# Attention: the events of a unit in a newly written order, and two buffers for the copied result

## The edit

The list of events was worked out from the number of fills that follow each group of scores, in rising order of fills. It is now written out word by word, and the fills of a pair come in another order: `f0.14` is fill 14 of pair 0 (an odd number is the second head of the pair), `s` scores, `v` a product, `V11` the last product of the unit before, `take1` and `out1` those of the second half of the unit before, and `max` a word of its own, which waits for the last fill of its pair. In the old list, of a full slot, it read `s0 f0.0 f0.1 shift1 s1 f0.2 f0.3 f0.4 V11 take1 f0.5 f0.6 s2 ...`, `out1` stood at group 5, `out0` at group 9, `shift0` at group 13, and each max right behind fill 17 of its pair. The copied result gets a buffer for each half.

```diff
-FILLS_PER_GROUP = [2, 5, 1, 1, 3, 0, 3, 0, 4, 1, 2, 1, 2, 2, 2, 1, 2, 2, 2, 0]
-assert sum(FILLS_PER_GROUP) == 2 * PAIR_FILLS
-EXTRA = {0: ["shift_own"], 1: ["prev"], 5: ["out_prev"], 9: ["out_now"], 13: ["shift 0"]}
+ORDER = (
+    "f0.14 f0.17 shift1 f0.11 s0 f0.12 f0.1 s1 f0.15 V11 take1 f0.8 f0.9 s2 s3 f0.0 f0.16 f0.4 v0 f0.10 s4 s5 f0.7 "
+    "f0.5 v1 f0.2 s6 f0.13 s7 v2 f0.6 f0.3 s8 f1.2 v3 take0 f1.17 s9 s10 f1.10 f1.6 v4 v5 max0 f1.0 f1.3 s11 f1.1 "
+    "s12 v6 f1.13 f1.8 s13 f1.9 v7 shift0 s14 f1.7 s15 f1.11 f1.16 v8 f1.14 s16 s17 f1.5 f1.12 v9 f1.15 s18 f1.4 "
+    "max1 out1 v10 out0 s19").split()
...
+def full_events():
+
+    ev = []
+    for word in ORDER:
+        name, number = word.rstrip("0123456789."), word.lstrip("shiftmaxoutkevV")
+        if name == "f":
+            ev.append(("fill", 1) + tuple(int(n) for n in number.split(".")))
+        elif name == "s":
+            ev.append(("scores", int(number)))
+        elif name in ("v", "V"):
+            ev.append(("pv", int(number), int(name == "V")))
+        elif name == "max":
+            ev.append(("max", int(number)))
+        else:
+            ev.append((name, int(number), int(number)))
+    return ev
+
+
+def part_of(e):
+
+    if e[0] in ("fill", "max") or e[:2] == ("shift", 0):
+        return "m"
+    return "p" if e[0] in ("pv", "take", "out") and e[2] else "s"
 
 
 def slot_events(kind):
 
...
+    return [e for e in full_events() if part_of(e) in kind]
...
-        ot = sb("ot", [P, QC])
+        ot = [sb(f"ot{c}", [P, QC]) for c in range(NQC)]
...
-                    if (pair, f) == (0, 0):
+                    if n == [x[0] for x in ev].index("fill"):
                         pe.wait_ge(stack_loaded[nxt], turn(ahead) * (STACK_DMAS * 16) + STACK_DMAS * 16)
...
-                        mm = pe.transpose(bank[:, t * P:(t + 1) * P], ot[:, t * P:(t + 1) * P], ident[:, :])
+                        mm = pe.transpose(bank[:, t * P:(t + 1) * P], ot[e[1]][:, t * P:(t + 1) * P], ident[:, :])
...
-                    act.copy(ot[:, :], p_out[:, :]).then_inc(s["out_taken"], 1)
+                    act.copy(ot[e[1]][:, :], p_out[:, :]).then_inc(s["out_taken"], 1)
...
-                    dve.wait_ge(s["fill_used"], ring_place(ev, n - 1, u))
+                    last_fill = max(i for i in range(n) if ev[i][0] == "fill" and ev[i][2] == pair)
+                    dve.wait_ge(s["fill_used"], ring_place(ev, last_fill, u))
```

More of the change, by code:

```diff
@@ L398 @@
 PAIR_FILLS = 2 * len(FILLS)
-ROTATED = 0
 LOAD_GROUP = 2
-FILLS_PER_GROUP = [2, 5, 1, 1, 3, 0, 3, 0, 4, 1, 2, 1, 2, 2, 2, 1, 2, 2, 2, 0]
-assert sum(FILLS_PER_GROUP) == 2 * PAIR_FILLS
-EXTRA = {0: ["shift_own"], 1: ["prev"], 5: ["out_prev"], 9: ["out_now"], 13: ["shift 0"]}
-def slot_events(kind):
[L408 to L453, removed]
@@ L456 @@
+def part_of(e):
+    if e[0] in ("fill", "max") or e[:2] == ("shift", 0):
+        return "m"
+    return "p" if e[0] in ("pv", "take", "out") and e[2] else "s"
+def slot_events(kind):
+    return [e for e in full_events() if part_of(e) in kind]
+assert len(ORDER) == 2 * PAIR_FILLS + NG + len(STEPS) + 2 * 4
+assert [e[1] for e in full_events() if e[0] == "scores"] == list(range(NG))
 RING = 3
@@ L468, in ring_bank @@
     full = [x for x in slot_events(FULL) if in_ring(x)]
-    return (third + (full.index(e) if e in full else e[3] - ROTATED)) % RING
+    return (third + (full.index(e))) % RING
 assert sum(map(in_ring, slot_events(FULL))) % RING == 1
```

## The program it belongs to

```python
qkv = hidden_states @ W_attn + b_attn
...
scores = jnp.einsum('bhqd,bhkd->bhqk', q, k) / jnp.sqrt(jnp.float32(D))
causal = cols <= rows
scores = jnp.where(causal, scores, jnp.float32(MASKED_BIAS))
scores = scores + alibi * m
probs = jax.nn.softmax(scores, axis=-1)
attn = jnp.einsum('bhqk,bhkd->bhqd', probs, v)
...
out = attn @ W_proj + b_proj
```

## Where the time went without the edit

| | us |
|---|---|
| median of 3 runs | 1284.74 (1283.96 to 1285.37) |
| the profiled execution | 1285.09 |
| its span | 1283.0 |
| PE busy in the span | 1151.5 (90%) |
| DVE busy | 854.2 (67%) |
| ACT busy | 570.3 (44%) |
| GpSimd busy | 252.5 (20%) |

### One profiled run, no edit

How to read it: one execution, slowest core, us unless ns; L and a number is a source line. 1 busy time by engine, 2 the same in 40 slices (tenths; PEclk the granted TensorE clock), 3 DMA queues, 4 the chain that set the end, 5 groups by cost and what they waited for, 6 DMA issues and landing times. The chain is left out here.

```text
span 1283.0 us, 31967 instructions
## 1 busy us (share of the span) xinstructions
PE 1151.5 (90%) x13584; PEld 706.5 (55%) x13584; DVE 854.2 (67%) x1741; ACT 570.3 (44%) x857; POOL 252.5 (20%) x433
## 2 busy tenths in 40 slices
PE   5979999989999998879999959995999999879998
PEld 2624344434443433456677533443888888856665
DVE  7488888889888886266233465896666666654432
ACT  3417778777778777630333126442111111112221
POOL 4410010010010010302576101234222222400000
PEclk9959999999999999999999969996999999989999
DMA  4501211122211110331433300002000000000000
GB/s 143 75 8 17 41 33 30 31 30 41 47 31 32 30 31 4 126 109 30 146 103 95 148 1 0 1 1 83 4 4 4 4 5 4 4 2 1 16 17 33
DMA packets 33720, 50.20 MB, mean 39 GB/s; under 512 B 11979, under 2 KB 22059, under 8 KB 32811
## 3 DMA queue, kind: packets, MB, share of 16 engines
q1 hardware_dynamic: 29067, 36.87, 12.8%
q0 software_dynamic: 3744, 10.23, 2.5%
q10 hardware_dynamic: 768, 1.05, 0.2%
HBM read 23.94 MB, written 9.31 MB: 26 GB/s over the span
## 5 line engine op out<-in xcount | busy, mean ns | idle before, releaser
L670 DVE TENSOR_REDUCE at_block_max<-at_p_ring 128x4 f32<-128x512 f32 x576 | 360.6, 685 | 49.5 <-PE at_p_ring L572 36.0
L647 ACT ACTIVATE at_probs<-at_p_score,abias 128x1024 f32<-128x1024 f32 (+2 forms) x320 | 317.8, 1029 | 88.7 <-PE at_p_score L598 45.6
L572 PE MATMUL at_p_ring<-kt,qt 64*128 64x128 bf16 (+3 forms) x1152 | 185.4, 283 | 10.6 <-DVE at_block_max L670 6.3
L621 PE MATMUL at_p_out<-at_probs,at_vs 128*32 128x512 f32 (+3 forms) x1536 | 165.3, 502 | 0.6 <-ACT at_probs L647 0.6
L598 PE MATMUL at_p_score<-qt,kt 64*128 64x512 bf16 (+3 forms) x768 | 151.6, 332 | 14.4 <-ACT at_probs L647 10.2
L572 PEld LDWEIGHTS at_p_ring<-kt,qt 64*128 64x128 bf16 x1152 | 70.8, 96 | 107.5 <-DVE at_block_max L670 84.3
L598 PEld LDWEIGHTS at_p_score<-qt,kt 64*128 64x128 bf16 x768 | 41.8, 94 | 87.9 <-ACT at_probs L647 63.8
L713 POOL TENSOR_TENSOR at_shift<-shift,at_row_max 128x16 f32<-128x16 f32 x32 | 7.1, 221 | 388.5 <-DVE at_row_max L676 388.5
L2099 ACT COPY rc_ta<-rc_bank 128x256 f32<-128x256 f32 x32 | 10.4, 375 | 149.5 <-PE rc_bank L1853 149.5
L606 PE MATMUL at_p_score<-key_mask,mask_rows 64*128 64x64 bf16 (+1 forms) x768 | 69.1, 201 | 0.0
L2247 PE MATMUL fi_p_in<-fi_xt,w_in 128*128 128x512 f32 x128 | 62.2, 609 | 0.7 <-ACT fi_xt L2285 0.7
(11 more groups left out here) (347 smaller groups left out, 2136.5 us busy)
## 6 DMA issues: line engine op xcount, KB each, us to landing
qt<-qparts SPq DMA_DIRECT2D x96, 64.0 KB, 2.5
kt<-kparts SPq DMA_DIRECT2D x96, 64.0 KB, 2.5
rows<-moe_chosen SPq DMA_DIRECT2D x4, 1024.0 KB, 4.8
w_routed<-in_w_routed_dram SPq DMA_DIRECT2D x1, 2816.0 KB
x<-in_x_dram SPq DMA_DIRECT2D x4, 512.0 KB, 9.3
moe_table<-rows SPq DMA_DIRECT2D x4, 512.0 KB, 2.7
out_dram<-x SPq DMA_DIRECT2D x4, 512.0 KB, 2.9
w_down<-in_w_down_dram SPq DMA_DIRECT2D x1, 1408.0 KB
```

The source lines that it names most:

```text
L572: mm = pe.matmul(bank[:, col:col + nb * P], qt[nxt][h * ROWS:(h + 1) * ROWS, pair, t * P:(t + 1) * P], kt[nxt][h * ROWS:(h + 1) * ROWS, pa ...
L621: mm = pe.matmul(p_out[32 * h:32 * h + 32, left(k):QC], vs[(now - e[2]) % BUFS][:, key, h, :], probs[g % PROBS][:, h % 2, at:at + w], star ...
L647: act.activation(probs[g % PROBS][:, :, 0:len(pairs) * w], p_score[g % 2][:, :, 0:len(pairs) * w], ACT.Exp, bias=abias[:, c * TPB + key:c ...
L670: dve.tensor_reduce(dst, src, AX.X, ALU.max).then_inc(s["fill_used"], 1)
```

## Timing with the edit

The edit saved 2.2% of the run time.

| | before | after |
|---|---|---|
| median, us | 1285.05 (1283.96 to 1286.22, 4 runs) | 1256.28 (1254.52 to 1257.95, 4 runs) |
| span of the profiled execution, us | 1283.0 | 1252.6 |
| DVE busy in the span, us | 854.2 | 850.5 |
| PE busy in the span, us | 1151.5 | 1140.3 |

The ratio of the times is 0.9776 (95% interval 0.9756 to 0.9796), 28.8 us less. The number of instructions is the same, 31967 in both, so what went is waiting.

A forecast was written before the change was run, and what follows sets the result against it. VectorE (DVE) was taken as the tightest queue, idle 3.3 us a unit; 1.3 us less in each of 15 units, 19.5 us, takes 1284.74 to 1265 us, range 1246 to 1281, faster with 0.78.

The forecast's parts named there:

- That VectorE is the bound and its idle time is what there is to win: 220 to 400 us: VectorE, reducing the fills, busy 158.16 of 180 us, is the tightest queue with real idle, 3.3 us a unit.
- The size: Fifteen units holding fills and scores: 1.3 of 3.3 us VectorE idle goes from each, 19.5 us, unit about 25.9 us.
- which waits the gain comes from: In each unit: most of the shift's 0.87 us and the transfer's 0.48 us, which end as late banks, would go.
- 0.87 us a unit of waiting for GpSimd: Between second maximum and its shift: TensorE's wait, 11.3 us in 13 units, mostly goes as outs, a product and two fills cover it.
- 0.48 us for the transfer of the turned rows: At the third scores: the wait on the row transfer, 6.2 us in 13 units, should go, with more work ahead.
- That the masked fills are moved apart: In the fill order: masked fills of both heads no longer follow one another; no separate size given.
- The strongest way to the other side, lost overlap of fills of one head: Fills of one head together: lost overlap makes TensorE the bound, adds 0.7 us to each of 15 units, 1295 us; slower 0.14.
- Prologue and end: Before and after the fifteen units: the prologue and the last unit should hardly change.

## Looking back

### Why the prediction was right in direction and range, and wrong in its reason

**The main cause.** VectorE, which reduces the fills (score blocks that TensorE writes into a ring of three PSUM banks), sets the length of a unit (one batch and four heads), and it idled because TensorE handed over banks late. The new list spaces the fills between scores, products and outs (results that TensorE turns into the same ring and VectorE divides) so that VectorE's waits for TensorE fall from 20.1 to 8.7 us in the 180 us from 220 to 400, a unit from 27.24 to 25.35 us, and the kernel from 1285.05 to 1256.28 us, ratio 0.9776. The largest part, and one that acts with the others, is where the fills stand. With the outs at the slot's end and the fills in rising number, the old list took 1283.57 us; with the new places of the fills alone 1271.92; with the new sequence of scores, products and shifts alone 1282.01; with both 1255.75. So the places bring 11.7 us with the old sequence and 26.3 with the new one, the sequence 1.6 us with the old places and 16.2 with the new ones. The usual unit in the profiled executions, 27.10, 26.29, 27.13 and 25.40 us, says the same in the main; there the sequence alone brings nothing with the old places and 0.9 us a unit with the new ones.

**That VectorE is the bound and its idle time is what there is to win: right.** Its share rose from 88 to 94% of that stretch, and in all eight kernels the time goes down roughly with its wait for TensorE (from 25.9 us at 1305.72 to 7.2 at 1255.75; the one that took 1282.01 waited 20.7, a little more than its time would say). The reductions read float32 from PSUM, and the row of 22 without a pause shows what is left: 13.82 / 22 = 0.63 us each, 36 a unit. The Trainium skill, "VectorE: DVE Perf Modes", section "The perf-mode tier table", says that a tensor_reduce runs at the plain rate only, from whatever memory; no run here tried another form of it.

**The size: too small, within the range.** 1.3 us a unit, 19.5 us and 1265 us were forecast; 1.89 us, 28.8 us and 1256.28 us came, inside 1246 to 1281. Over half of the 3.3 us of idle went, not 40%. That 1265 us came so near is luck, as the two waits that it was added up from weren't where the time came from.

**The step that failed: which waits the gain comes from.** It was put down to TensorE's 0.87 us a unit of waiting for GpSimd, which splits the second row maximum before TensorE turns it (the second shift), and to 0.48 us for the transfer of the turned rows. Neither gave the gain.

The wait for GpSimd did nearly vanish in the new kernel (0.4 us in 370 us). But before the change it left VectorE one idle piece of 0.46 us a unit; the two longest pieces, 0.66 and 0.74 us, had other causes, as one stood ahead of this wait and one 8 us behind it, past ten reductions in a row:

```profile
314.31 0.22 PE L584 MATMUL at_p_ring<-ident,at_shift 128*128 128x128 bf16 x1 [0.86 <-POOL at_shift L718]
315.10 6.17 DVE L670 TENSOR_REDUCE at_block_max<-at_p_ring 128x4 f32<-128x512 f32 x10 [0.46 <-PE at_p_ring L572]
```

In the old list with only the outs and the last product (of probabilities by values) moved to the end, the wait for GpSimd vanished as well, and the kernel took 1283.57 us, 0.25% less (0.11 to 0.40%), where 15 x 0.87 us would have been 13 us. Where an out had been taken away, from 232.29 to 234.95 us, TensorE still did two products, two groups of scores and one fill, and VectorE idled for 0.96 us, as it had around the out before (0.23 and 0.74 us). In the new list the outs' place is worth 20.4 us: with the outs put back in the middle it took 1276.73 us, and the wait for GpSimd was back at 5.3 us in 180, 0.76 a unit. But that wait left VectorE only 0.22 us; the longest idle piece, 0.68 us, stood ahead of it, where TensorE then did a product and a group of scores with nothing for VectorE. So by these traces the outs at the end pay mostly because they give VectorE work in a stretch without fills, and a stall of TensorE costs what VectorE idles for it, not its own length.

The transfer's 0.48 us was read from the row of the weight loads, 13 waits. The matmuls themselves waited in four units only, 3.3 us, and just these four of the thirteen units from 147 us on were longer than 27.24 us (27.61 to 28.31, 2.8 us together):

```profile
PE at_p_score L598 <- DMA qt<-at_rows: 3.3, 4, 1.2
```

In the profiled execution after, such a wait of a matmul came once from 130 us on while fills still ran, 1.23 us, and that unit took 28.20 us in place of 25.35. So in these two executions it cost as much after the change as before.

**That the masked fills are moved apart: made, but worth nothing.** With the new list's fills named in rising number, so that masked fills of both heads again follow one another, the kernel took 1255.75 us against 1256.28.

**The strongest way to the other side, lost overlap of fills of one head: not seen in the new list, and the other list shows a risk.** The same naming of fills in the old places took 1305.72 us, 20 us more than before, so the naming can cost twice the 10.5 us that were feared (0.7 us in each of fifteen units), but not where the fills are spaced. A part of it is the wait for GpSimd at the second shift, 1.21 us there in place of 0.86, behind which VectorE idled 0.91 us in place of 0.46; whether lost overlap is in the rest was not settled. The Trainium skill, "TensorEngine Tiling (Array Packing)", section "Key Properties", says that tiles of the array work independently; that agrees with the trace after, in which two fills, one of each head, take 0.39 us together by their modelled ends, and one alone the same:

```profile
247.03 0.39 PE L557 MATMUL at_p_ring<-kt,qt 64*128 64x512 bf16 x2
...
248.80 0.39 PE L557 MATMUL at_p_ring<-kt,qt 64*128 64x512 bf16 x1
```

**Prologue and end: right.** The first reduction starts at 67.76 us before and 67.21 after, and the last at 503.2 and 472.4; 15 units of 1.89 us less make 28.4 of the 28.8. In the profiled executions the fifteen units took 412.9 and 383.4 us, 29.5 of the 30.4 us between their spans.

**What stays open.** The four parts act together and no sum of single ones gives the whole. How much of "the places" is the one stretch around the fifth and sixth scores and how much the two fills ahead of the shift was not separated. The two buffers for the copied result were not taken back by themselves; with them and the outs at the end, the old list gained 0.25%. How often a row transfer comes late, and what it costs then, was seen in one profiled execution of each kernel only.

### What to carry to other kernels

Where one engine feeds another through a ring of a few buffers, read the producer's order for its stretches between two hand-overs, and compare each with what the consumer has in the ring; a stretch that is longer ends as idle time of the consumer. Removing one such stretch, or one wait of the producer, brings little while others stand in the same round (0.25% here), and the last ones bring much (1.3 to 2%), so such a list is judged as a whole, and a part that did nothing alone is tried again with the others. A wait of the producer is priced by the idle piece that it leaves the consumer (0.46 us for one of 0.86 here), not by its own length.

### What the runs showed that was not expected

The same part, the outs at the slot's end, was worth 0.25%, some 3 us, in the old list (1283.57 us) and 20.4 us in the new one (1276.73 and 1256.28). And the order of the fills, which are all of one size for VectorE, with all other events in place, moved the old list by 20 us (ratio 1.0155) and the new one by nothing (1255.75 and 1256.28 us). In the profiled execution after, one late transfer made a single unit 2.85 us longer: TensorE idled for 1.23 us, and then its granted clock was 0.50 for 3 us.
